# Tail channels' 3x3 convolution as banded TensorE products over image rows

### Which function is being tuned?

```python
x = x + window_attention(group_norm(x))   # shifted 7x7 windows, 6 heads of 32, QKV and output projection
x = x + conv3x3_depthwise(group_norm(x))  # 'SAME' zero padding, one 3x3 filter per channel, plus bias
# group_norm: (g - mean) / sqrt(var + 1e-5) over (H, W, the 6 channels of a group)
```

### Which lines change?

The tail tokens lie on both partition halves: of each strip, windows 0 to 3 lie on partitions 0 to 63 and windows 4 to 7 on partitions 64 to 127, 196 tokens each. So the tail's residual and statistics handle 128x196 per strip instead of 64x392, the high and low parts are made by two instructions of 64x196, the tail half of the projection becomes two float32 products of 196 columns for each of the two halves (four in all), and the 64-column products of attention with V are reordered.

The tail's convolution leaves ScalarE and GpSimd. SyncE stores the tail's x1 (the sum after attention) row by row into a buffer in memory. GpSimd normalises it in place, four instructions an image, and SyncE stores that too (z). SyncE then reads both back with image rows on partitions (28 rows and 2 border rows, three shifted groups of z and one of x1, and a row of biases), in four chunks of 16 channels for each image. TensorE multiplies a chunk by a banded matrix per channel, built once at the start, 16 products of 112 columns; ScalarE copies the sums out, and SyncE stores them by 16 transfers. By count from the code an image then has, from SyncE, 30 transfers that store x1 and z (21504 pieces of at most 112 bytes), 40 that read (3872 pieces of at most 920 bytes) and 64 that store results (3584 pieces of 224 bytes). Removed are `products`, `add_products`, the tail's border copies and its part of the drain; the last image's tail goes through memory as well.

```diff
-LAG_STATS, LAG_NORM, LAG_SCORES, LAG_OUT, LAG_PROJ, LAG_CONV, LAG_TAIL = -10, -1, 1, 2, 3, 11, 12
+LAG_STATS, LAG_NORM, LAG_SCORES, LAG_OUT, LAG_PROJ, LAG_CONV = -10, -1, 1, 2, 3, 11
+LAG_Z, LAG_READ, LAG_ROWS = 12, 14, 15
...
+KR, RP, CP = HALF + 2, WW + 2, WW + 2
+CHUNKS = 4
+QCH = TAIL // 4
+RUN = 4 * CP - 2
+ZC = 2 * 4 * 4 * CP
+CHUNK_COLS = 4 * 2 * WW
...
+            def send(rows, n, pair, done):
+                for r0, nr, to_row in row_pieces(pair):
+                    for g, c0, nc_, to_col in COL_PIECES:
+                        src = x1tail(n, 2 * pair, 2)[64 * g:64 * g + 64, :].rearrange("c (r w) -> c r w", w=HALF)
+                        dst = rows[n % 2, to_row:to_row + nr, :, to_col:to_col + nc_].rearrange("r c w -> c r w")
+                        sp.dma_start(dst, src[:, r0:r0 + nr, c0:c0 + nc_]).then_inc(done, 16)
...
+            def send_z(n, pair):
+                sp.wait_ge(z_made, 4 * n + pair + 1)
+                send(z_rows, n, pair, z_sent[pair])
...
+            def read_chunk(j):
+                n, k, last = j // CHUNKS, j % CHUNKS, j >= IMAGES * CHUNKS - 2
+                arrived = chunk_in[j % 2 + 2 * last]
+                if k == 0:
+                    for pair in range(4):
+                        sp.wait_ge(x1_sent[pair], sends(pair) * (n + 1))
+                        sp.wait_ge(z_sent[pair], sends(pair) * (n + 1))
+                if j == 0:
+                    sp.wait_ge(rows_clear, 64)
+                    sp.wait_ge(bias_sent, 16)
+                if j >= 2 and not last:
+                    sp.wait_ge(chunk_stored[j % 2], 16 * 16 * (j // 2))
+                if last:
+                    sp.wait_ge(resid, 4 * ALL)
+                buf = chunk_buf(j)
+                for g in range(4):
+                    rows, off = (x1_rows, 1) if g == 3 else (z_rows, g)
+                    flat = rows[n % 2, :, :, :].rearrange("r c w -> r (c w)")
+                    for h in range(2):
+                        src = flat[h * HALF:h * HALF + KR, :].rearrange("r (q x) -> r q x", q=4)[
+                            :, :, 4 * k * CP + off:4 * k * CP + off + RUN]
+                        dst = buf[32 * g:32 * g + KR, h * ZC // 2:(h + 1) * ZC // 2].rearrange(
+                            "p (q x) -> p q x", q=4)[:, :, 0:RUN]
+                        sp.dma_start(dst, src).then_inc(arrived, 16)
...
+            def store_chunk(j):
+                n, k = j // CHUNKS, j % CHUNKS
+                sp.wait_ge(chunk_out, j + 1)
+                buf = chunk_buf(j)
+                out = y_tail[n, :, :].rearrange("(h c) (r w) -> h c r w", h=2, w=WW)
+                for q in range(4):
+                    y = buf[32 * q:32 * q + HALF, 0:CHUNK_COLS].rearrange("p (i h w) -> p i h w", i=4, h=2)
+                    ch = q * QCH + 4 * k
+                    for h in range(2):
+                        sp.dma_start(out[h, ch:ch + 4, 0:25, :].rearrange("c r w -> r c w"),
+                                     y[3:HALF, :, h, :]).then_inc(chunk_stored[j % 2], 16)
+                        sp.dma_start(out[1 - h, ch:ch + 4, 26 - h:29 - h, :].rearrange("c r w -> r c w"),
+                                     y[0:3, :, h, :]).then_inc(chunk_stored[j % 2], 16)
...
+        def row_pieces(pair):
+            if pair < 3:
+                return [(0, 2 * WS, 2 * WS * pair + 4)]
+            return [(0, 2 * WS - 3, 2 * WS * pair + 4), (2 * WS - 3, 3, 1)]
+        COL_PIECES = [(0, 0, 28, 4), (1, 0, 25, 32), (1, 25, 3, 1)]
...
+                zn, zr = stage(n, r, LAG_Z)
+                if live(zn, zr) and zr < 2:
+                    send_z(zn, 2 * zr)
+                    send_z(zn, 2 * zr + 1)
+                rn, rr = stage(n, r, LAG_READ)
+                if live(rn, rr) and rr % 2 == 0 and rn < IMAGES - 1:
+                    read_chunk(rn * CHUNKS + rr // 2)
+                if (rn, rr) == (IMAGES - 1, 0):
+                    for k in range(CHUNKS):
+                        read_chunk(rn * CHUNKS + k)
+                pn, pr = stage(n, r, LAG_PROJ)
+                if live(pn, pr) and pr % 2:
+                    send_x1(pn, pr // 2)
...
-                for w in range(2):
-                    wi = pair * 2 + w
-                    for q in range(3):
-                        out = psO[64 * (q % 2):64 * (q % 2) + 64, q // 2, wi * L:wi * L + L]
-                        p0 = (q * 2 + w) * L
-                        last = mm(out, V[:, r % 2, wi, q, :], PT[:, pair % 2, p0:p0 + L],
-                                  start=True, stop=True)
+                for w, q in ((0, 0), (0, 1), (0, 2), (1, 1), (1, 0), (1, 2)):
+                    wi = pair + 4 * w
+                    if q < 2:
+                        out = psO[64 * q:64 * q + 64, 0, wi * L:wi * L + L]
+                    else:
+                        out = psO[64 * w:64 * w + 64, 1, pair * L:pair * L + L]
+                    p0 = (q * 2 + w) * L
+                    last = mm(out, V[:, r % 2, pair * 2 + w, q, :], PT[:, pair % 2, p0:p0 + L],
+                              start=True, stop=True)
...
-                c0 = NW + 128 * tl
-                mixed(psO[:, tl, 0:TOK], slice(c0, c0 + 128), om[:, :], ots[:, :], True).then_inc(proj_done, 1)
+                    pe.wait_ge(o_high, upto(3, g, 3))
+                    pe.wait_ge(o_low, upto(2, g, 2))
+                    mixed(psO[:, 0, 0:TOK], slice(NW, NW + 128), om[:, :], ots[:, :], True).then_inc(proj_done, 1)
+                    return
+                for first in (True, False):
+                    for h in range(2):
+                        cols = slice(h * GT, h * GT + GT)
+                        w, v = (wm[:, NW + 128:NW + CH], om[:, cols]) if first else (wpt[:, :], ots[:, cols].bitcast(f32))
+                        last = mm(psO[64 * h:64 * h + 64, 1, 0:GT], w, v, start=first, stop=not first)
+                last.then_inc(proj_done, 1)
...
+            def make_bands():
+                pe.wait_ge(taps_loaded, 16 * 11)
+                for b, bank_ in enumerate((psO[:, 0, :], psO[:, 1, :], psR[:, 0, :], psR[:, 1, :])):
+                    for i in range(7):
+                        m = 7 * b + i
+                        last = mm(bank_[:, i * TAIL:(i + 1) * TAIL], place_tap[:, 32 - m:160 - m], taps_t[:, :],
+                                  start=True, stop=True)
+                    last.then_inc(band_sums, 1)
...
+            def convolve_rows(n, r, j):
+                if j >= IMAGES * CHUNKS - 2:
+                    pe.wait_ge(chunk_in[j % 2 + 2], 160)
+                else:
+                    pe.wait_ge(chunk_in[j % 2], 160 * (j // 2 + 1))
...
+                buf, out, k = chunk_buf(j), chunk_bank(n, r, j), j % CHUNKS
+                for i in range(4):
+                    for q in range(4):
+                        v = buf.rearrange("p (h x) -> p h x", h=2)[:, :, (4 * q + i) * CP:(4 * q + i) * CP + WW]
+                        last = mm(out[32 * q:32 * q + HALF, i * 2 * WW:(i + 1) * 2 * WW],
+                                  bands[:, q * QCH + 4 * k + i, :], v, start=True, stop=True)
+                last.then_inc(chunk_sums, 1)
...
-            def products(n, r, share):
-                q, g = r // 2, step(n, r)
-                def shifted(tap):
-                    return x1tail(n, 0, 128, TAIL_STEP * q + tap // 3, tail_rows(q), tap % 3, WW)
-                if share == 0 and q == 0:
-                    act.wait_ge(fixed, FIX * (n + 1))
-                if share == 0:
-                    if g >= 2:
-                        act.wait_ge(stored_t[q % 2], 16 * (g // 2))
-                    A(yt[:, q % 2, 0:tail_rows(q) * WW].rearrange("p (a b) -> p a b", b=WW), shifted(TAPS[0]),
-                      ACT.Identity, scale=weff[:, 1, TAPS[0]:TAPS[0] + 1], bias=b2[:, 1:2]).then_inc(prods, 1)
-                for i in (2 * share, 2 * share + 1):
-                    if 8 * g + i >= RING:
-                        act.wait_ge(conv_p, 8 * g + i - RING + 1)
-                    tap = TAPS[1 + i]
-                    A(product(q, i).rearrange("p (a b) -> p a b", b=WW), shifted(tap),
-                      ACT.Copy, scale=weff[:, 1, tap:tap + 1]).then_inc(prods, 1)
+            def evacuate_chunk(n, r, j):
+                act.wait_ge(chunk_sums, j + 1)
+                A(chunk_buf(j)[:, 0:CHUNK_COLS], chunk_bank(n, r, j)[:, 0:CHUNK_COLS], ACT.Copy).then_inc(chunk_out, 1)
...
-            def add_products(n, r, share):
-                q, g = r // 2, step(n, r)
-                acc = yt[:, q % 2, 0:tail_rows(q) * WW]
-                for i in (2 * share, 2 * share + 1):
-                    pool.wait_ge(prods, 9 * g + i + 2)
-                    if i:
-                        pool.wait_ge(conv_p, 8 * g + i)
-                    TT(acc, acc, product(q, i), ALU.add).then_inc(conv_p, 1)
+                for h in range(2):
+                    pool.wait_ge(high, upto(2, g, h + 1))
+                    TT(group_of(xts[64 - 64 * h:128 - 64 * h, r % 2, :], h), wt(nt[64 * h:64 * h + 64, :]),
```

(95 more changed lines are left out.)

293 lines of the change are left out of this document (160 added, 133 removed).

### What does the profiler show before the change?

One profiled execution on the slowest core, in us unless ns is written; L12 is line 12 of the kernel. 1 busy time (PEld: TensorE's weight loads), 2 busy tenths in 40 slices (PEclk: granted clock), 3 DMA queues, 4 the chain that ended last, 5 costly groups with the idle time before them and its releaser, 6 DMA issues.

```text
span 1108.5 us, 30559 instructions; the slowest of 8 cores (1101.9 to 1108.5 us)
## 1 busy us (share of the span) xinstructions
PE 967.1 (87%) x12624; PEld 747.2 (67%) x12624; DVE 927.2 (84%) x1656; ACT 830.1 (75%) x1788; POOL 770.0 (69%) x594
## 2 busy tenths in 40 slices
PE   2699999889999999999989999898989899888673
PEld 1477777677767777777767777676777667666442
DVE  3356668889998999889998999889999887877797
ACT  1577776888868887888878897888878887787542
POOL 1344444788758885788858886788758887687755
PEclk9999999999989999899989999899989999899667
DMA  7400002000030003000030002100000000000001
GB/s 200 114 1 2 3 2 89 16 25 25 11 109 25 24 25 103 23 22 13 25 109 25 25 16 96 38 10 24 25 23 25 16 25 26 7 24 25 24 35 75
DMA packets 13243, 42.40 MB, mean 38 GB/s; under 512 B 1840, under 2 KB 6576, under 8 KB 12208
## 3 DMA queue, kind: packets, MB, share of 16 engines
q1 hardware_dynamic: 11936, 39.00, 10.8%
q10 hardware_dynamic: 1168, 1.45, 0.5%
HBM read 20.71 MB, written 19.73 MB: 36 GB/s over the span
## 4 chain that ended last, share of the span: by engine, by line
PE 27%; POOL 27%; DVE 21%; issue 13%; ACT 8%; DMA 2%; ACTq 0%; POOLq 0%; SPq 0%; DVEq 0%
POOL yt L871 15%; PE psR L380 11%; DVE ym L1158 9%; POOL sT L835 8%; PE psO L380 6%; PE psO L453 4%; PE psT L436 3%; PE psS L400 3%; POOL P L843 3%; DVE mx L976 2%; ACT prod L731 2%; DVE sm L985 2%; DVE sT L970 2%; ACT V L665 2%; ACT P L673 1%
## 5 line engine op out<-in xcount | busy, mean ns | idle before, releaser
L871 POOL TENSOR_TENSOR yt<-yt,prod 128x448 f32<-128x448 f32 (+1 forms) x240 | 329.6, 1374 | 25.0 <-ACT prod L731 6.3
L1158 DVE SCALAR_TENSOR_TENSOR ym<-x1m,weff,ym 128x784 f32<-128x784 f32 (+1 forms) x248 | 343.5, 1386 | 3.8
L835 POOL TENSOR_TENSOR sT<-sT,mx 128x588 f32<-128x588 f32 x128 | 190.3, 1486 | 86.7 <-DVE mx L976 86.7
L843 POOL TENSOR_TENSOR P<-P,rc 128x588 f32<-128x588 f32 x128 | 174.3, 1362 | 84.8 <-DVE rc L994 80.7
L380 PE MATMUL psR<-xn,wm 128*128 128x400 f32 x384 | 177.1, 543 | 38.5 <-issue 29.4
L453 PE MATMUL psO<-PT,V 128*64 128x49 f32 x3072 | 166.9, 233 | 34.1 <-ACT PT L684 28.4
L453 PEld LDWEIGHTS psO<-PT,V 128*64 128x64 f32 x3072 | 139.1, 139 | 71.2 <-ACT PT L684 31.8
L665 ACT ACTIVATE V<-psR 64x192 f32<-64x192 f32 x512 | 165.4, 323 | 16.0 <-PE psR L380 5.3
L673 ACT ACTIVATE P<-sT 128x588 f32<-128x588 f32 x128 | 90.5, 707 | 89.6 <-POOL sT L835 88.8
L436 PE MATMUL psT<-ident,P 128*128 128x128 f32 x768 | 140.1, 292 | 6.5 <-ACT PT L684 4.0
L985 DVE TENSOR_REDUCE sm<-P 128x12 f32<-128x588 f32 x128 | 97.8, 764 | 55.8 <-ACT P L673 55.7
(11 more groups left out here) (109 smaller groups left out, 1804.9 us busy)
## 6 DMA issues: line engine op xcount, KB each, us to landing
Xm<-in_x SPq DMA_DIRECT2D x7, 1568.0 KB, 9.5
out<-ym SPq DMA_DIRECT2D x24, 392.0 KB, 2.4
Xt<-in_x SPq DMA_DIRECT2D x16, 392.0 KB, 11.2
out<-yt SPq DMA_DIRECT2D x23, 224.0 KB, 2.0
out<-ym SPq DMA_DIRECT2D x7, 420.0 KB, 2.8
Xm<-in_x SPq DMA_DIRECT2D x2, 784.0 KB, 11.8
out<-yt SPq DMA_DIRECT2D x7, 140.0 KB, 1.8
out<-Xm SPq DMA_DIRECT2D x2, 224.0 KB, 3.0
```

The source lines that it names most:

```text
L835: TT(v, v, per_head(mx[:, h, :]), ALU.subtract).then_inc(centred, 1)
L843: TT(v, v, per_head(rc[:, h, :]), ALU.mult).then_inc(probs, 1)
L871: TT(acc, acc, product(q, i), ALU.add).then_inc(conv_p, 1)
L1158: v_.scalar_tensor_tensor(out=y, in0=v, scalar=weff[:, 0, tap:tap + 1], in1=y, op0=ALU.mult, op1=ALU.add).then_inc(conv_m, 1)
```

### What were the times without the change?

| engine or queue | busy us | share of span | instructions |
|---|---|---|---|
| PE (matrix products) | 967.1 | 87% | 12624 |
| DVE (VectorE) | 927.2 | 84% | 1656 |
| ACT (ScalarE) | 830.1 | 75% | 1788 |
| POOL (GpSimd) | 770.0 | 69% | 594 |
| DMA, SyncE's queue: 11936 packets, 39.00 MB | | 10.8% of 16 engines | |
| DMA, ScalarE's queue: 1168 packets, 1.45 MB | | 0.5% of 16 engines | |

### What was expected?

Where convolutions run, TensorE and VectorE (92% busy each), coupled by slot order, were taken as the bound. From 1107 us, -107 (51 strips times 2.1), +40 (end), +5 (bands) gave 1045 us, range 995 to 1150.

### What happened to the run time?

The kernel now needs 20.5% more time.

The changed kernel takes 1354.14 us (median of 4 runs, 1325.88 to 1367.48) against 1108.03 us before: slower, by a ratio of 1.2049 (95% interval 1.1965 to 1.2133). The prediction, 1045 us, was wrong in its direction, and the measured time lies outside its range (995 to 1150). The profiled execution took 1364.2 us on the slowest core (core 4).

The account below looks back on a forecast made before the run.

Parts of the forecast that it names:

- The price of a small piece: SyncE's transfers: 30 ns a small piece, estimated from the queues' mean packets, 54 us an image, inside its 111 us.
- transfers inside the engines' time cost next to nothing: Transfers between norms: 54 us fit inside an image's 111 us, so the sum has no term for them there.
- waits for a first chunk or a free x1 cell: Between the two transfer prices, 30 and 76 ns, such waits were to cost some us an image.
- The strongest way to slower: Transfers at 76 ns a piece: 138 us an image, each image waits for its chunks, about 1230 us; slower overall 0.24.
- The end: Last image's tail through memory: 40 reads and 64 stores of 0.33 us or more, partly behind shorter taps: +40 us.
- The start: Building the bands at the kernel's start was to add 5 us.
- The pace of the computing engines: Strips with convolution: about 13.9 us instead of 16.0, over 51 strips 2.1 us each, -107 us.
- TensorE's three terms: TensorE per strip: attention products -0.8 us, tail projection -1.0, banded products +0.6, leaving about 12.5 us.
- the tail's projection: On TensorE: half saved, costing about one float32 product instead of three, 61 us left, 67 us gained (-1.0 a strip).
- the banded products: TensorE's new products for the tail's convolution: an estimated 0.6 us added a strip.
- the attention products: On TensorE: about a third of 166.9 us saved, since alternating halves can overlap, -0.8 us a strip.
- VectorE's taps: On VectorE: 1.8 us each beside GpSimd's additions, 1.05 us after them; without those additions about 0.9 us less a strip.

### Why was the prediction wrong?

The change moves the tail's convolution from ScalarE and GpSimd to TensorE, and the tail's x1 and z go out to memory row by row in 21,504 pieces of at most 112 bytes an image. **The main cause of the loss is these stores: so many small pieces, at a pitch of 232 bytes in buffers that are read back, hold up SyncE's queue, which carries nearly all transfers, and the engines wait for it.** With the same number of stores and bytes in long pieces of up to 1568 bytes, in buffers that nobody reads, the kernel took 1079.5 us instead of 1354.1, faster than the 1108 us before.

1. *The price of a small piece failed.* The prediction estimated 30 ns from the mean packets of the old queues, thus 54 us of transfers an image, well inside the time of the engines. The changed kernel's packets cost 58 ns on average, 117 us an image with the loads. Against the run with long pieces (4952 us of transfer-engine time for 100711 packets), each of the 156672 packets more cost, on the core that each run's page shows, 29.6 ns in ordered lines of 128 bytes ((9586 - 4952)/156672), 36.3 ns scattered on multiples of 256 bytes, 58.6 ns scattered at 232 bytes, 63.7 ns at 232 bytes with the buffers also read back, and 69.3 ns in lines of 116 bytes. Over the eight cores these prices spread to 23 to 30, 19 to 36, 42 to 59, 58 to 73 and 69 to 77 ns, so scattered pieces at 256 bytes were no dearer than ordered ones at 128. So 30 ns was near the price at pitches of 128 and 256 bytes, and the kernel stores at 232. The pitch is not all of a price: with the products of each chunk two slots later and the same transfers, the mean packet cost 46 to 54 ns over the cores, against 55 to 64 in the changed kernel.

   The loss of 275 us against long pieces splits, by medians, into about 97 us for storing to buffers that are read back (1354 to 1258), 108 us for the pitch (1258 to 1150), and 70 us for the number of pieces (1150 to 1080). Runs of one kernel scatter by some 20 us or more, and the runs in unread buffers were timed apart from the changed kernel, so the shares are rough.

   The Trainium skill, "DMA: Bandwidth & Descriptors", section "Specifications", says that below 512 bytes a transfer engine reads, modifies and writes. The runs agree that short pieces cost (the 70 us above), though none shows that reading itself; but with all of these pieces under 512 bytes the time still went from 1150 us at a pitch of 256 bytes to 1258 at 232. The same page of the Trainium skill, section "How a descriptor splits into AXI transactions", says of what is fetched that a piece which starts off a 256-byte boundary begins in a transaction at the boundary below it. Such a start alone is not what costs here: counted from the buffer's start, the pieces at a pitch of 256 bytes start 4, 16 or 128 bytes behind a boundary, and they were cheap. By the layout, a pitch of 232 or 116 bytes also makes some pieces cross such a boundary, and 256 or 128 none. Whether crossing is the reason, or neighbours that share a line of memory, and which length of line matters, was not measured.

2. *That transfers inside the engines' time cost next to nothing failed too.* The prediction named waits for a first chunk or a free x1 cell at some us an image, but its sum has no term for them. Even at 58 ns the counted pieces take 28960 * 58 / 16 = 105 us an image, below the engines' 111 us, and with everything else in the queue 117 us; but an image took 150.5 us on the slowest core and 140 to 144 on the others. With the pieces scattered at 232 bytes in unread buffers, the queue's work was 90 to 110 us an image on the eight cores, and an image still took 127 to 136 us. The work is not spread evenly: between the norm and the first chunk all of z must be stored and read back, through the same queue as x1, the loads and the results. In the changed kernel TensorE waited 97.1 us for chunks and VectorE 73.8 us for cells of x1 that z had not left. With the products two slots later the time fell to 1293 us only, as ScalarE then waited 100.0 us for result stores in that queue. A single store of 0.33 us took 7.22 us to issue.

3. *The strongest way to slower was named, and it is what happened, but sized too low.* It was transfers at 76 ns a piece, 138 us an image and 1230 us; "slower" as a whole had a chance of 0.24. The measured price was below 76 ns and the time above 1230 us: an image took more than the sum of its transfers, 150.5 us, and the end was longer.

4. *The end was under-sized.* After the last image's norm the prediction added 40 us; measured on the slowest core were 117.8 us against 49.1, +68.7. SyncE's 40 reads, 32 of them of some 0.82 us, and 64 stores follow each other there; the prediction had put 0.33 us or more on each. With the trip through memory left out the end was 57.9 us; with long pieces it was 104.8. The trip thus costs 47 us at the end even where pieces are long, and its small pieces 13 more on that core; on the other seven the end was 124 to 134 us, against 98 to 105 with long pieces. The start cost 9.5 us, against 5 forecast.

5. *The pace of the computing engines came out, but partly by luck.* Forecast was 13.9 us a strip, 111 us an image; with the trip left out an image took 111.4 us, with long pieces 111.9, against 125.1 before. Before's pace was read from instruction counts as 16.0 us a strip, where the norms' spacing gives 125.1/8 = 15.6, so the gain was 1.7 us, not 2.1. The terms under the forecast missed in part. TensorE was to need 12.5 us a strip and VectorE 14.7 - 0.5 - 0.9 = 13.3; with long pieces TensorE was busy 97% of 14.0 us, 13.6, and VectorE 12.6. So TensorE still sets the pace, and what was allowed on top of the terms covered the miss. TensorE's three terms promised 1.2 us a strip, 77 us in all; its busy time fell by 30.7 us (967.1 to 936.4, the building of the bands included). They were taken from the busy times of single lines, which overlap: before, these add up to 1502 us in the 967.1 us in which TensorE was busy. By such lines, with long pieces, the tail's projection took 35.9 + 32.8 = 68.7 us (forecast 61) instead of half of 256.3, the banded products 35.6 us (0.56 us a strip, forecast 0.6), and the attention products gave 32 us (166.9 to 134.9), not the 50 forecast. VectorE's taps took 1185 ns instead of 1386 without GpSimd's additions beside them. Without the trip the whole took 1029 us (one run): the change would gain 7% if its data moved for nothing.

Left open: why storing to buffers that are read back costs some 97 us more than storing to buffers that are not, what makes a pitch of 232 or 116 bytes dear, and what holds SyncE up while it issues.

### What carries over to other kernels?

Before work is moved to an idle engine through memory, count the pieces that the layout makes, not the bytes, and look at their pitch: beside long pieces, one of at most 112 bytes cost 19 to 36 ns of a transfer engine at a pitch of 128 or 256 bytes and 42 to 77 ns at 232 or 116 bytes here. A pitch rounded up to 256 bytes brought the kernel from 1258 to 1150 us in buffers that nobody reads; what it would do to the reads was not run. Contiguous runs of a partition are better still (1080 us, also unread). A sum of transfers that fits below the engines' pace is not free when one engine issues, one after the other, also what the engines wait for: half of the small pieces alone cost 37 or 74 us, all of them 275.

### What did the runs show of the hardware?

An issue takes longer behind many small pieces: a store of one tile that took SyncE 0.33 us before took 7.22 us behind nine issues of small pieces, and nine stores of z took 29.09 us, where the same nine in long pieces took 7.55 us. TensorE's clock fell with its waits: the granted clock from 400 to 908 us was 0.97 before, 0.87 in the changed kernel and 1.00 with long pieces, where PE was 97% busy. At the end of the changed kernel PE was busy for 14.28 of 20 us (1290 to 1310) at a granted clock of 0.93, and then for 6.73 of 30 us (1310 to 1340) at 0.50, the lower level (1.2 GHz). There a banded product took 394 ns, where its median had been 260. The two windows (columns as in the windows above), and the line's durations early and late (ns min/median/max, first and last start us):

```profile
1290.00:1310.00 20.00, 14.28 (x44) 7.20 (x36) 8.28 (x8) 2.70 (x4) 0.00 (x0) 0.93 0.74 50
1310.00:1340.00 30.00, 6.73 (x128) 5.23 (x128) 0.00 (x0) 1.63 (x3) 0.00 (x0) 0.50 0.45 127
```

```profile
L711 PE MATMUL psR<-Z,bands x928: 257/260/394, 283.5 to 1314.7; 128*28 128x112 f32 x186
...
L711 PE MATMUL psO<-Xm,bands x64: 386/394/394, 1330.1 to 1339.7; 128*28 128x112 f32 x64
```
